# Attention and experts on one core: scatters in four parts and rounds in other places

## The chip, the cores and the metric

The kernel runs on one core of a Trainium2 chip. A core has five engines that run their own instruction streams: PE (TensorE, matrix products into the PSUM banks), DVE (VectorE), ACT (ScalarE), POOL (GpSimd) and SP (SyncE, which here only issues DMAs). They are ordered by semaphores alone. The metric is the device time of one launch in microseconds (us).

## The reference

The input x has 32 sequences of 512 tokens, 256 wide, in float32. A layer is attention with 16 heads of 16, a residual and a layer norm, then a mixture of 8 experts of which each token takes the best 2, a residual and a layer norm:

```python
qkv = (x @ w_qkv).reshape(b, s, 3, N_HEADS, HEAD_DIM)
q, k, v = jnp.moveaxis(qkv, 2, 0)
attn = jax.nn.softmax(jnp.einsum('bqhd,bkhd->bhqk', q, k) * SCALE, axis=-1)
out = jnp.einsum('bhqk,bkhd->bqhd', attn, v).reshape(b, s, d) @ w_proj + b_proj
x = _layernorm(x + out)
...
top_v, top_i = jax.lax.top_k(x @ Wg.T, K)
gates = jax.nn.softmax(top_v, axis=-1)
pos = jnp.cumsum(onehot, axis=0) - 1          # place of each token in its expert, at most cap
h = jnp.einsum('ecd,edf->ecf', exp_batches, W1); inp, gate = jnp.split(h, 2, axis=-1)
exp_out = jnp.einsum('eci,eid->ecd', jax.nn.gelu(inp, approximate=False) * gate, W2)
x = _layernorm(x + segment_sum(gate-weighted exp_out))
```

## The kernel before

One program does three stages. In the first, an iteration `b` from -1 to 33 works on several sequences at once: the scores of sequence b, the projections to q, k and v of sequence b+1 (`xT`, `qk0` to `qk3`, `v0`, `v1`), the output projection and the norm of sequence b-1 (`oT`, `proj0`, `proj1`) and the routing of sequence b-2 (`x1T`, `logit`, `logitT`, `place`). In the second, units of 512 or 256 expert rows go through two products, and results are added to `x1` in HBM by indirect DMAs. The third normalises the result.

An iteration has 16 cells of 4 pairs. A pair is two matmuls of the scores of one head and one block of tokens: `rows`, whose maxima DVE takes (`reduction`), and `cols`, which ACT turns into exponentials. The four heads of a group make a section of 16 pairs (cells 0 to 3, 4 to 7, and so on; a place such as (2, 14) is pair 14 of section 2, so pair 2 of cell 11). "pv" multiplies the exponentials by v into a bank of its own. Everything else on PE is a round. The table `ORDER` (lines 59 to 76) says where in its cell each round stands, and all of PE, ACT and DVE follow it. Pairs and rounds take seven PSUM banks in turn (`BANKS`, `TURNS`): a pair takes two turns, the rounds in `HALVED` two and the others one, and each turn waits until the turn seven before it is emptied. The rounds in `HALVED` use half of the array's rows at a time, as the pairs do; the other rounds and "pv" use all of them.

DVE's small steps stand at places in two tables in its `body`: `route` (the top two experts, their numbers, `hot`, `lead`, gates, `pos`, `over`) and `norm` (statistics of `y`). After pair 11 of each section DVE makes the reciprocal for `turn`.

POOL has its own order in its `body` (lines 761 to 803): `split_x`, which makes `x_t_hi` and `x_t_lo` for `qk` and `v`; `normalise(g)`, which scales a group's output after `turn`; `split_qk(n)`, which adds the halves of a q or k block and splits it; `count_experts`; `add_values(n)`; `find_slots`, which ends in `row`'s last columns and the slot numbers; `scatter`, eight indirect DMAs that write the rows of sequence b-2 into the expert table in HBM; then the deviation and the four normalised rows of sequence b-1, which `x1T` of the next iteration reads; `normalise(0)`, `add_values(1)`, and the residual with its bias (`xb`). ACT may empty `qk2` only after `split_qk(0)`, and `qk3` after `split_qk(1)`, since they share buffers.

SP, in its order: for each section the 12 loads of a group of q and k into `stack`, the maxima of a group into `stack` (from `peak_rows`), at section 0 the store of x1, at section 3 the load of x of sequence b+2, and in the first ten iterations two blank fills of the expert table for each section (`s_fill`). One more blank block is issued at b == 10, section 3; from there on `scatter` waits for all of them (`FILLED`). In the last iteration SP loads the first units after the scatter of sequence n_seq - 3 has landed.

Of the kernel before, what the change touches and what calls it, by code (L numbers as in the profile page):

```python
# [17 lines left out]
P = 128  # L18
TILES = 4
SEQ = P * TILES  # L20
DIM = 256
KT = DIM // P
# [16 lines left out]
TOPK = 2  # L39
# [20 lines left out]
    [0, 1, 2, "pv", 3, "xT", "x1T"],  # L60
    [0, 1, "pv", 2, 3],
    [0, "logit", "turn1", 1, 2, 3, "pv"],
    ["peak3", 0, 1, "qk0", 2, 3, "pv"],
    [0, 1, "qk1", 2, 3, "pv", "logitT"],
    [0, 1, 2, "pv", 3, "peak0"],
    [0, 1, 2, "turn2", "pv", 3],
    [0, "qk2", 1, 2, 3, "pv"],
    [0, 1, "qk3", 2, 3, "pv"],
    [0, 1, "v0", 2, 3, "pv"],
    [0, 1, 2, "turn3", 3, "peak1", "pv"],  # L70
    ["place", 0, 1, "oT", "pv", 2, 3],
# [227 lines left out]
def attention_and_experts(nc, x, w_qkv, w_proj, b_proj, w_gate, w1, w2, x1_dram, table):  # L299
# [12 lines left out]
    with ExitStack() as ctx:  # L312
# [201 lines left out]
        def _(sp):  # L514
# [31 lines left out]
            def body(it):  # L546
# [3 lines left out]
                for s in range(4):  # L550
# [49 lines left out]
                    if s == 3 and it.known and b == per:  # L600
                        sp.dma_start(table_rows[EXPERTS * per], blank[:].rearrange("p t c -> p (t c)")).then_inc(s_fill, 16)
# [24 lines left out]
        def _(pool):  # L626
# [45 lines left out]
            def body(it):  # L672
                b = it.b

                def add_values(n):
                    wait_emptied(pool, s_free, it.emptied(f"v{n}"))
                    values = v[(it.odd + 1) % 2][:, 2 * n:2 * n + 2, :, 0:HD]
                    pool.tensor_tensor(values, values, v_part[:].rearrange("p (t h d) -> p t h d", t=2, h=HEADS),
                                       ALU.add).then_inc(s_v, 1)

                def split_x():
                    for n in range(KT):
# [6 lines left out]
                def split_qk(n):  # L689
                    par = (it.odd + 1) % 2  # L690
# [22 lines left out]
                def count_experts():  # L713

                    pool.wait_ge(s_route, (b - 2) * ROUTE + HOT)
# [9 lines left out]
                def find_slots():  # L725
                    wait_emptied(pool, s_free, it.emptied("place"))
# [25 lines left out]
                def scatter():  # L752
                    pool.wait_ge(s_token, b - 1)
                    pool.wait_ge(s_fill, (b - 1) * (16 * EXPERTS) if it.filling else FILLED)
                    settle(pool, s_waited_pool)
                    for k in range(TOPK):
                        for t in range(TILES):
                            c = k * TILES + t
                            pool.indirect_dma_start(  # L759
                                table, bass.IndirectOffsetOnAxis(ap=slot[:, c:c + 1], axis=0), row[it.odd][:, t, :], None,  # L760
                                bounds_check=EXPERTS * cap - 1, oob_is_err=False).then_inc(s_scatter, 16)

                if it.on(1) and b >= 0:
                    split_x()
                normalise(1)
                if it.on(1) and b >= 0:
# [5 lines left out]
                if it.on(1) and b >= 0:  # L772
                    split_qk(2)
                    split_qk(3)
                if it.on(1):
                    add_values(0)
                normalise(3)
                if it.on(-2):
                    find_slots()
                    scatter()  # L780
                if it.on(-1):
                    pool.wait_ge(s_bn, 8 * b)
                    settle(pool, s_waited_pool)
                    pool.tensor_scalar(var_eps[:], mv[:, :, 1], EPS, None, ALU.add).then_inc(s_pool, 1)
                    pool.wait_ge(s_pool, 2 * b - 1)
                    pool.tensor_tensor(rstd[:], var_eps[:], half[:], ALU.pow).then_inc(s_pool, 1)
                    pool.wait_ge(s_pool, 2 * b)
                    wait(pool, s_scatter, (b - 2) * (16 * TOPK * TILES))
                    wait(pool, s_y, (b - 2) * 16)
                    settle(pool, s_waited_pool)  # L790
                    for t in range(0 if it.known and b == n_seq else TILES):
                        pool.tensor_scalar(row[1 - it.odd][:, t, 0:DIM], y[:, t, :], mv[:, t, 0:1], rstd[:, t:t + 1],
                                           ALU.subtract, ALU.mult).then_inc(s_x1, 1)
                normalise(0)
                if it.on(1):
                    add_values(1)
                if it.on(1):
                    pool.wait_ge(s_x[1 - it.odd], it.pairs(1))
                    if it.on(-1):
                        wait_emptied(pool, s_free, it.emptied("proj1"))  # L800
                    pool.tensor_tensor(xb[(it.odd + 1) % 2][:], xs[1 - it.odd],
                                       bias[:].rearrange("p (a c) -> p a c", a=1).to_broadcast([P, TILES, DIM]),
                                       ALU.add).then_inc(s_xb, 1)
# [243 lines left out]
        def _(act):  # L1047
# [55 lines left out]
            def body(it):  # L1103
# [81 lines left out]
                if it.last():  # L1185
# [38 lines left out]
        def _(dve):  # L1224
# [304 lines left out]
            def body(it):  # L1529
# [96 lines left out]
                def route_gates(n):  # L1626

                    if n == 0:
# [104 lines left out]
                for kind, where, which in STEPS:  # L1733
                    if kind == "pair":
# [5 lines left out]
                        if which == 11 and it.on(-1 if where < 3 else 0):  # L1740
                            turn(f"turn{(where + 1) % 4}", (where + 1) % 4)
# [183 lines left out]
```

## Time and profile before

| | us |
|---|---|
| median of 3 runs | 3198.0 (3197.28 to 3198.33) |
| the profiled execution | 3197.97 |
| its span | 3196.2 |
| mean granted clock of TensorE | 0.968 |
| PE, DVE, ACT, POOL busy in the span | 2954.4, 2440.1, 2209.5, 1771.9 |

The span is the time from the first to the last instruction of the profiled execution; busy is the time in which an engine worked. The end of a matmul is modelled, so PE's busy time says less than the distance between starts. A wait is put down to what came last.

### The profile page before, as it was taken

To read this page: it belongs to the slowest core of one execution; us is meant where nothing else is said; L and a number is where in the kernel's file an instruction comes from. 1 tells how busy PE (TensorE), PEld (TensorE's weight loads), DVE (VectorE), ACT (ScalarE), POOL (GpSimd) and SP (SyncE) were. 2 spreads that over 40 slices of the span, in tenths; PEclk is the share of its full clock that TensorE was granted. 3 is DMA by queue.
4 is the path that set the end of the run, shared out by engine and by line. 5 is a ranking of instruction groups with operands and counts; after the bars stand their busy time and mean duration, and the time that the engine had idled before them with its cause. 6 is when DMAs were issued, how large, how long until landed. Compare 5 with 4: busy or idle time off the path is not lost. (4 is left out here: it accounts for less than half of the span.)

```text
span 3196.2 us, 63612 instructions
## 1 busy us (share of the span) xinstructions
PE 2954.4 (92%) x21037; PEld 1919.7 (60%) x21037; DVE 2440.1 (76%) x5277; ACT 2209.5 (69%) x4282; POOL 1771.9 (55%) x2036
## 2 busy tenths in 40 slices
PE   7999999979999999999999979999999999999940
PEld 4454544534444544445454438888888888888840
DVE  7888888868887888888888757767766677676758
ACT  3888888868887888888888765666665566566620
POOL 4567677657676776767767444333433433433343
PEclk8999999989999999999999999999999999999975
DMA  3555555433333333333333347878877877778759
GB/s 117 157 165 173 173 166 175 126 88 100 83 108 85 96 100 85 106 90 98 100 82 106 82 111 143 177 150 168 164 152 149 162 161 164 157 157 162 154 139 315
DMA packets 412530, 435.23 MB, mean 136 GB/s; under 512 B 223017, under 2 KB 313521, under 8 KB 412209
## 3 DMA queue, kind: packets, MB, share of 16 engines
q1 hardware_dynamic: 356144, 346.36, 43.8%
q0 software_dynamic: 51168, 67.68, 10.2%
q10 hardware_dynamic: 4896, 17.17, 1.4%
q8 instruction: 169, 2.77, 0.4%
q14 instruction: 153, 1.25, 0.1%
HBM read 183.93 MB, written 146.15 MB: 103 GB/s over the span
## 5 line engine op out<-in xcount | busy, mean ns | idle before, releaser
L1650 DVE TENSOR_REDUCE peak<-ps 128x1 f32<-128x512 f32 x2048 | 1321.8, 682 | 295.9 <-PE ps L996 290.3
L1168 ACT ACTIVATE probs<-ps 128x512 f32<-128x512 f32 x2048 | 1109.4, 619 | 187.0 <-PE ps L1006 179.0
L1006 PE MATMUL ps<-stack 50*128 50x512 f32 x2048 | 727.2, 440 | 5.6 <-DVE peak L1650 2.2
L996 PE MATMUL ps<-stack 48*128 48x512 f32 x2048 | 719.9, 437 | 6.3 <-DVE peak L1650 3.0
L996 PEld LDWEIGHTS ps<-stack 48*128 48x128 f32 x2048 | 335.4, 188 | 421.7 <-issue 255.6
L1024 PE MATMUL ps<-probs,v 128*17 128x512 f32 x4096 | 542.3, 601 | 1.1 <-ACT probs L1168 1.1
L668 POOL DMA_INDIRECT x<-o,out_token x144 | 231.2, 1605 | 370.4 <-ACT o L1077 331.1
L1470 DVE TENSOR_TENSOR v<-ps,v 128x512 f32<-128x512 f32 (+1 forms) x288 | 187.8, 656 | 305.8 <-ACT v L1063 305.3
L949 PE MATMUL ps<-w_buf,qk_hi 128*128 128x256 f32 x2160 | 386.9, 281 | 1.9 <-DVE qk_lo L1475 1.9
L668 POOL DMA_INDIRECT x<-y,out_token x126 | 201.7, 1601 | 324.6 <-ACT y L1077 196.5
L935 PE MATMUL ps<-x_t_hi,stack 128*128 128x512 f32 x1152 | 364.7, 398 | 9.0 <-DVE v L1470 7.0
L1006 PEld LDWEIGHTS ps<-stack 50*128 50x128 f32 x2048 | 330.8, 186 | 39.6 <-ACT qk L1107 14.6
L1063 ACT ACTIVATE v<-ps 128x512 f32<-128x512 f32 (+1 forms) x288 | 163.0, 571 | 266.9 <-PE ps L935 266.7
L949 PEld LDWEIGHTS ps<-w_buf,qk_hi 128*128 128x128 f32 x2160 | 335.2, 188 | 7.6 <-issue 2.1
L935 PE MATMUL ps<-w_qk_hi,stack 128*128 128x512 f32 (+1 forms) x1152 | 327.1, 370 | 8.3 <-DVE v L1470 5.3
L759 POOL DMA_INDIRECT expert_rows<-row,slot x256 | 256.1, 1000 | 123.4 <-issue 67.3
L949 PE MATMUL ps<-w_buf,qk_lo 128*128 128x256 f32 x1080 | 303.3, 281 | 0.0
L935 PEld LDWEIGHTS ps<-x_t_hi,stack 128*128 128x128 f32 x1152 | 213.7, 189 | 60.7 <-issue 8.6
L692 POOL TENSOR_TENSOR qk<-qk 128x512 f32<-128x512 f32 x124 | 159.2, 1284 | 145.9 <-ACT qk L1107 145.9
L935 PEld LDWEIGHTS ps<-w_qk_hi,stack 128*128 128x128 f32 x1152 | 206.4, 189 | 48.7 <-issue 5.7
L935 PE MATMUL ps<-x_t_lo,stack 128*128 128x512 f32 x576 | 228.2, 396 | 0.0
L1107 ACT COPY qk<-ps 128x512 f32<-128x512 f32 x256 | 137.5, 589 | 120.5 <-PE ps L871 113.8
(222 smaller groups left out, 5200.2 us busy)
## 6 DMA issues: line engine op xcount, KB each, us to landing
stack<-qk_hi SPq DMA_DIRECT2D x1020, 64.0 KB, 2.3
expert_rows<-blank SPq DMA_DIRECT2D x81, 520.0 KB, 4.1
xs<-in_L_ffn_W SPq DMA_DIRECT2D x144, 256.0 KB, 4.5
probs<-in_L_ffn_W SPq DMA_DIRECT2D x144, 256.0 KB, 4.4
probs<-in_L_ffn_W SPq DMA_DIRECT2D x72, 512.0 KB, 5.9
stack<-qk_lo SPq DMA_DIRECT2D x510, 64.0 KB, 2.3
qk<-expert_rows SPq DMA_DIRECT2D x168, 128.0 KB, 6.1
xs<-in_L_attn_x SPq DMA_DIRECT2D x32, 512.0 KB, 4.2
```

Source lines behind the costliest of these rows:

```text
L668: pool.indirect_dma_start(x1_dram, bass.IndirectOffsetOnAxis(ap=out_token[n % 2][:, t:t + 1], axis=0), out[n % 2][:, t, :], None, bounds_c ...
L692: pool.tensor_tensor(qk[n % 2][:, 0], qk[n % 2][:, 0], qk[n % 2][:, 1], ALU.add).then_inc(s_qk, 1)
L759: pool.indirect_dma_start(table, bass.IndirectOffsetOnAxis(ap=slot[:, c:c + 1], axis=0), row[it.odd][:, t, :], None, bounds_check=EXPERTS ...
L935: last = pe.matmul(ps_hid[f % 2][:, part, 0:cols(n)], w[n % 2][k][:, w_cols], xx[n % 2][:, k, 0:cols(n)], start=i == 0, stop=i == 3 * KT - 1)
L949: last = pe.matmul(ps_out[:, t, :], hh[n % 2][:, f, t * P:(t + 1) * P], w[n % 2][:, f, :], start=i == 0, stop=i == 3 * FT - 1)
L996: pe.matmul(ps[it.bank(("rows", n))][:], q_stack[s][part, h, t * P:(t + 1) * P], k_stack[s][part, h, :], start=True, stop=True).then_inc(s ...
L1006: pe.matmul(ps[it.bank(("cols", n))][:], k_stack[g][part, h, t * P:(t + 1) * P], q_stack[g][part, h, :], start=True, stop=True).then_inc(s ...
L1024: last = pe.matmul(ps_pv[32 * h:32 * h + HD + 1, :], v[par][:, t, HG * g + h, :], probs[:, (HG * t + h) % RING, :], start=t == 0, stop=t = ...
L1063: act.activation(act_in[f % 2][:, 0:cols(n)], ps_hid[f % 2][:, 0, 0:cols(n)], ACT.Gelu).then_inc(s_gelu, 1)
L1168: act.activation(probs[:, j % RING, :], ps[it.bank(("cols", s * UNITS + j))][:], ACT.Exp, scale=SCALE).then_inc(s_exp, 1)
L1470: dve.tensor_tensor(hid[f % 2][:, 0:cols(n)], ps_hid[f % 2][:, 1, 0:cols(n)], act_in[f % 2][:, 0:cols(n)], ALU.mult).then_inc(s_mul, 1)
L1650: dve.tensor_reduce(peak[s % 2][:, u:u + 1], ps[it.bank(("rows", n))][:], AX.X, ALU.max, negate=True).then_inc(s_max, 1)
```

## The change

`ORDER` places the rounds anew. The scatter of a sequence is issued an iteration later (`ago=3`), in four parts of two DMAs each, between the splits of q and k. On POOL `add_values(0)` and the residual (`add_bias`) move behind `find_slots`. DVE makes the reciprocal for `turn` at places of the table `TURNED`, and `route` and `norm` have new places. The last blank fill is issued at b == per - 1. In the last iteration but one (b == n_seq) no scatter stands ahead of `deviation`; in the last, the scatters of two sequences stand around the slots, ACT does `high_x(1)` after `empty("x1T")`, and DVE does `turn_rows(1)` and `low_x(1)` later.

```diff
 ORDER = [
-    [0, 1, 2, "pv", 3, "xT", "x1T"],
-    [0, 1, "pv", 2, 3],
-    [0, "logit", "turn1", 1, 2, 3, "pv"],
-    ["peak3", 0, 1, "qk0", 2, 3, "pv"],
-    [0, 1, "qk1", 2, 3, "pv", "logitT"],
-    [0, 1, 2, "pv", 3, "peak0"],
-    [0, 1, 2, "turn2", "pv", 3],
-    [0, "qk2", 1, 2, 3, "pv"],
+    [0, 1, "pv", 2, 3, "xT"],
+    ["x1T", 0, 1, "pv", 2, "turn1", 3],
+    [0, "peak3", 1, 2, 3, "pv"],
+    [0, 1, 2, "logit", "pv", 3],
+    [0, "qk0", 1, "qk1", 2, 3, "logitT", "pv"],
+    [0, 1, 2, "pv", "peak0", 3],
+    [0, 1, "turn2", 2, "pv", 3],
+    [0, 1, "qk2", 2, 3, "pv"],
     [0, 1, "qk3", 2, 3, "pv"],
     [0, 1, "v0", 2, 3, "pv"],
-    [0, 1, 2, "turn3", 3, "peak1", "pv"],
-    ["place", 0, 1, "oT", "pv", 2, 3],
-    [0, "proj0", 1, 2, 3, "pv"],
-    [0, 1, "proj1", 2, 3, "pv"],
-    [0, "turn0", 1, 2, 3, "pv"],
-    ["peak2", 0, 1, "v1", 2, 3, "pv"],
+    [0, "turn3", 1, 2, 3, "pv"],
+    ["peak1", 0, "place", 1, "oT", 2, "pv", 3],
+    [0, "proj0", 1, 2, "pv", 3],
+    [0, "proj1", 1, 2, 3, "pv"],
+    [0, 1, "turn0", 2, 3, "pv"],
+    ["peak2", 0, "v1", 1, 2, "pv", 3],
 ]
+TURNED = (15, 14, 10, 15)
+LEADS = (2, 2)
...
-                    if s == 3 and it.known and b == per:
+                    if s == 3 and it.known and b == per - 1:
...
-                def scatter():
-                    pool.wait_ge(s_token, b - 1)
-                    pool.wait_ge(s_fill, (b - 1) * (16 * EXPERTS) if it.filling else FILLED)
-                    settle(pool, s_waited_pool)
-                    for k in range(TOPK):
+                def scatter(part, ago=3):
+
+                    q = b - ago
+                    if 0 <= q < n_seq:
+                        if part == 0:
+                            pool.wait_ge(s_token, q + 1)
+                            pool.wait_ge(s_fill, (q + 1) * (16 * EXPERTS) if q + 2 < per else FILLED)
+                            settle(pool, s_waited_pool)
+                        for c in (2 * part, 2 * part + 1):
+                            pool.indirect_dma_start(
+                                table, bass.IndirectOffsetOnAxis(ap=slot[:, c:c + 1], axis=0),
+                                row[q % 2][:, c % TILES, :], None,
+                                bounds_check=EXPERTS * cap - 1, oob_is_err=False).then_inc(s_scatter, 16)
...
+                if it.known and b == n_seq:
+                    normalise(1)
+                    for part in range(4):
+                        scatter(part)
+                    count_experts()
+                    normalise(2)
+                    normalise(3)
+                    find_slots()
+                    deviation()
+                    return
+                if it.last():
+                    for part in range(4):
+                        scatter(part)
+                    count_experts()
+                    find_slots()
+                    for part in range(4):
+                        scatter(part, 2)
+                    return
+                split_x()
+                scatter(0)
+                split_qk(0)
                 normalise(1)
-                if it.on(1) and b >= 0:
-                    split_qk(0)
-                    split_qk(1)
-                if it.on(-2):
-                    count_experts()
+                scatter(1)
+                count_experts()
+                split_qk(1)
+                scatter(2)
                 normalise(2)
...
+                split_qk(2)
                 normalise(3)
...
+                split_qk(3)
+                scatter(3)
+                find_slots()
+                add_values(0)
+                add_bias()
+                deviation()
+                normal_rows()
                 normalise(0)
...
+                add_values(1)
...
                     high_x(0)
-                    high_x(1)
                     gelu(0, 0)
                     gelu(0, 1)
                     empty("x1T")
+                    high_x(1)
...
-                        if where == 2 and which == 4 and it.on(-2):
+                        if (where, which) == LEADS and it.on(-2):
...
-                norm = {(3, 4): (statistics, 0), (3, 5): (aggregates, 0),
-                        (3, 8): (statistics, 1), (3, 9): (aggregates, 1)}
+                norm = {(3, 4): (statistics, 0), (3, 7): (aggregates, 0), (3, 9): (statistics, 1), (3, 10): (aggregates, 1)}
...
-                route = {(1, 9): (route_experts,), (1, 10): (route_chosen,), (1, 11): (route_hot,),
-                         (1, 12): (route_lead,), (2, 6): (route_gates, 0), (2, 7): (route_gates, 1),
-                         (2, 13): (route_pos,), (2, 14): (route_over,)}
+                route = {(1, 8): (route_experts,), (1, 9): (route_chosen,), (1, 13): (route_hot,), (2, 1): (route_lead,),
+                        (2, 7): (route_gates, 0), (2, 11): (route_gates, 1), (3, 3): (route_pos,), (3, 4): (route_over,)}
...
                 if it.last():
-                    turn_rows(1)
-                    low_x(1)
                     product(0, 0)
                     product(0, 1)
+                    turn_rows(1)
                     low_h(0, 0)
                     low_h(0, 1)
                     product(0, 2)
+                    low_x(1)
...
-                        if which == 11 and it.on(-1 if where < 3 else 0):
+                        if which == TURNED[where] and it.on(-1 if where < 3 else 0):
```

## Rows read from the trace of the kernel before

**Rows 1.** Busy time by stretch: us, PE, PEld, DVE, ACT, POOL, clock, DMA share, GB/s

```profile
100.00:1600.00 1500.00, 1447.34 (x11693) 732.25 (x11689) 1229.87 (x2809) 1228.90 (x2509) 1050.62 (x1358) 0.99 0.41 119
668.00:676.00 8.00, 6.39 (x46) 2.95 (x46) 3.00 (x5) 3.75 (x8) 7.92 (x8) 0.58 0.01 3
```

**Rows 2.** Waits of PE, 100 to 1760 us: us in total, times, longest

```profile
PE ps L845 <- POOL row L792: 32.6, 25, 18.3
PE ps L871 <- POOL x_t_lo L686: 16.8, 25, 0.7
```

**Rows 3.** Timeline of POOL over one iteration: start, us, instruction, idle before

```profile
898.49 2.38 POOL L801 TENSOR_TENSOR xb<-xs,bias 128x1024 f32<-128x1024 f32 x1
...
907.74 1.29 POOL L692 TENSOR_TENSOR qk<-qk 128x512 f32<-128x512 f32 x1 [2.46 <-ACT qk L1107]
...
909.78 1.29 POOL L696 TENSOR_TENSOR qk_lo<-qk,qk_hi 128x512 fp32r<-128x512 f32 x1
...
936.70 1.13 POOL L759 DMA_INDIRECT expert_rows<-row,slot  x1 [0.93 <-POOL token L750]
938.13 0.97 POOL L759 DMA_INDIRECT expert_rows<-row,slot  x1 [0.30 <-issue]
...
954.97 2.37 POOL L801 TENSOR_TENSOR xb<-xs,bias 128x1024 f32<-128x1024 f32 x1
```

**Rows 4.** Timeline of POOL at three places

```profile
652.91 1.13 POOL L759 DMA_INDIRECT expert_rows<-row,slot  x1 [18.82 <-DMA expert_rows<-blank]
...
998.53 0.98 POOL L759 DMA_INDIRECT expert_rows<-row,slot  x1 [4.21 <-issue]
...
1908.76 1.04 POOL L786 TENSOR_TENSOR rstd<-var_eps,half 128x4 f32<-128x4 f32 x1
```

**Rows 5.** Timeline of PE: `qk0`, then cell 7 and parts of cell 8

```profile
961.31 0.50 PE L871 MATMUL ps<-x_t_hi,w_qk_hi 64*128 64x512 f32 x2 [0.69 <-POOL x_t_lo L686]
...
975.74 0.39 PE L996 MATMUL ps<-stack 48*128 48x512 f32 x1
...
975.98 0.39 PE L996 MATMUL ps<-stack 48*128 48x512 f32 x1
976.40 0.49 PE L1006 MATMUL ps<-stack 50*128 50x512 f32 x1
976.82 1.05 PE L1024 MATMUL ps<-probs,v 128*17 128x512 f32 x8
977.81 0.50 PE L996 MATMUL ps<-stack 48*128 48x512 f32 x1
...
978.15 0.39 PE L996 MATMUL ps<-stack 48*128 48x512 f32 x1
...
980.01 0.39 PE L996 MATMUL ps<-stack 48*128 48x512 f32 x1
980.33 1.05 PE L1024 MATMUL ps<-probs,v 128*17 128x512 f32 x8
```

**Rows 6.** Timeline of ACT from `v1` to cell 2

```profile
1066.81 0.59 ACT L1107 COPY v<-ps 128x512 f32<-128x512 f32 x1 [0.80 <-PE ps L884]
...
1071.13 2.32 ACT L1107 COPY x_t<-ps 128x512 f32<-128x512 f32 x4
1073.34 2.58 ACT L1168 ACTIVATE probs<-ps 128x512 f32<-128x512 f32 x5
```

**Rows 7.** Timeline of DVE, cells 5 and 6

```profile
1087.26 3.06 DVE L1650 TENSOR_REDUCE peak<-ps 128x1 f32<-128x512 f32 x5
```

**Rows 8.** Waits of PE, 1740 to 1990 us

```profile
PE ps L845 <- POOL row L792: 7.3, 3, 4.9
PE ps L845 <- DVE row L1766: 4.6, 1, 4.6
PE ps L935 <- DVE v L1470: 3.7, 2, 3.4
```

**Rows 9.** DMA issues on the page: KB each, median us from issue to landing

```profile
stack<-qk_hi SPq DMA_DIRECT2D x1020, 64.0 KB, 2.3
```

More of the change, by code:

```diff
@@ L675, in add_values @@
                 def add_values(n):
+                    if not it.on(1):
+                        return
                     wait_emptied(pool, s_free, it.emptied(f"v{n}"))
@@ L681, in split_x @@
                 def split_x():
-                    for n in range(KT):
+                    for n in range(KT if it.on(1) and b >= 0 else 0):
                         wait_emptied(pool, s_free, it.emptied("xT"))
@@ L689, in split_qk @@
                 def split_qk(n):
+                    if not it.on(1) or b < 0:
+                        return
                     par = (it.odd + 1) % 2
@@ L713, in count_experts @@
                 def count_experts():
+                    if not it.on(-2):
+                        return
                     pool.wait_ge(s_route, (b - 2) * ROUTE + HOT)
@@ L725, in find_slots @@
                 def find_slots():
+                    if not it.on(-2):
+                        return
                     wait_emptied(pool, s_free, it.emptied("place"))
@@ L750, in find_slots @@
                     pool.tensor_scalar(token[:], token[:], float(SEQ), None, ALU.add).then_inc(s_token, 1)
-                def scatter():
-                    pool.wait_ge(s_token, b - 1)
-                    pool.wait_ge(s_fill, (b - 1) * (16 * EXPERTS) if it.filling else FILLED)
-                    settle(pool, s_waited_pool)
-                    for k in range(TOPK):
-                        for t in range(TILES):
[L758 to L761, printed above, removed]
@@ L763, in body @@
-                if it.on(1) and b >= 0:
-                    split_x()
-                normalise(1)
-                if it.on(1) and b >= 0:
-                    split_qk(0)
-                    split_qk(1)
-                if it.on(-2):
-                    count_experts()
-                normalise(2)
[L772 to L776, printed above, removed]
-                normalise(3)
@@ L778, in body @@
[L778 to L793, printed above, removed]
@@ L794, in body @@
-                normalise(0)
[L795 to L803, printed above, removed]
+                def scatter(part, ago=3):
[10 more added lines that the diff above has]
+                                bounds_check=EXPERTS * cap - 1, oob_is_err=False).then_inc(s_scatter, 16)
@@ new lines, in deviation, with normal_rows @@
+                def deviation():
+                    if it.on(-1):
+                        pool.wait_ge(s_bn, 8 * b)
+                        settle(pool, s_waited_pool)
+                        pool.tensor_scalar(var_eps[:], mv[:, :, 1], EPS, None, ALU.add).then_inc(s_pool, 1)
+                        pool.wait_ge(s_pool, 2 * b - 1)
+                        pool.tensor_tensor(rstd[:], var_eps[:], half[:], ALU.pow).then_inc(s_pool, 1)
+                def normal_rows():
+                    if it.on(-1) and not (it.known and b == n_seq):
+                        pool.wait_ge(s_pool, 2 * b)
+                        wait(pool, s_scatter, (b - 2) * (16 * TOPK * TILES))
+                        wait(pool, s_y, (b - 2) * 16)
+                        settle(pool, s_waited_pool)
+                        for t in range(TILES):
+                            pool.tensor_scalar(row[1 - it.odd][:, t, 0:DIM], y[:, t, :], mv[:, t, 0:1], rstd[:, t:t + 1],
+                                               ALU.subtract, ALU.mult).then_inc(s_x1, 1)
@@ new lines, in add_bias @@
+                def add_bias():
+                    if it.on(1):
+                        pool.wait_ge(s_x[1 - it.odd], it.pairs(1))
+                        if it.on(-1):
+                            wait_emptied(pool, s_free, it.emptied("proj1"))
+                        pool.tensor_tensor(xb[(it.odd + 1) % 2][:], xs[1 - it.odd],
+                                           bias[:].rearrange("p (a c) -> p a c", a=1).to_broadcast([P, TILES, DIM]),
+                                           ALU.add).then_inc(s_xb, 1)
@@ new lines, in body @@
+                if it.known and b == n_seq:
[7 more added lines that the diff above has]
+                    deviation()
+                    return
+                if it.last():
[5 more added lines that the diff above has]
+                        scatter(part, 2)
+                    return
```

## The prediction

> **What bounds the kernel now.** I read the table of stretches first. In the attention stage (100 to 1600 us) PE is busy 1447 of 1500 us at full clock, DVE and ACT 1230 and 1229 (82%), POOL 1051 (70%) [rows 1]: PE sets the pace, two engines are close behind it, POOL has room on average. An iteration is read from one instruction that comes once in it: `add_bias` starts at 898.49 and at 954.97, so 56.5 us [rows 3]. Next the chain of waits of PE: almost all its idle time has two causes [rows 2]. The round `x1T` waits for POOL's normalised rows (32.6 us in 25 times, one of them 18.3), `qk0` waits for POOL's `x_t_lo` (16.8 us in 25 times, 0.7 at most). So POOL matters by its order: the eight scatters stand in front of `deviation` and the row normalisation, and `split_x` of the next iteration stands behind them.
>
> PE's own cost has to be read from starts, since ends are modelled [rows 5]. Pair to pair takes 0.24 us (975.74 to 975.98). A pair takes 0.32 when "pv" follows (980.01 to 980.33), "pv" 0.99, and the first pair after it 0.34 (977.81 to 978.15). Going from the halved kinds (pairs, xT, x1T, oT, qk, v) to the whole-array kinds (pv, turn, peak, logit, logitT, proj, place) costs about 0.09, going back about 0.10. The same rows hold a hidden wait that no idle column shows: pair 3 of cell 7 has its rows at 975.98, but its columns only at 976.40 and "pv" at 976.82, so some 0.5 us after what the pitch asks.
>
> The last reading is the other two engines. ACT runs from 1066.81 (the copies behind `v1`) to past 1076 with no idle mark: it copies four `x_t` halves in 2.32 us and then five exponentials in 2.58, a pitch of 0.49 [rows 6]. So around `xT` and `x1T` ACT is as late as PE. DVE does five reductions in 3.06, a pitch of 0.60, without a gap in cells 5 and 6 [rows 7].
>
> **The change, part by part.** *One-time stalls.* (a) The last blank DMA goes out an iteration earlier, and each scatter one later. POOL's first scatter of the iteration after the fill waited 18.82 us for it [rows 4], `x1T` 18.3 of that [rows 2], and PE then ran at a granted 0.58, mostly the lower level, for the next 8 us [rows 1], which I put at 1 us more. Now that landing has more than a whole iteration: -19. (b) Inside the scatters POOL stood still 4.21 us once, with no cause that the profile shows [rows 4]; a second such stop, in the last iterations, ends in an `x1T` wait of 4.9 [rows 8], the first in one like it. The scatters now lie in four places, three of them ahead of a wait for `qk0`, for `hot` or for `turn3`, so such a stop is mostly covered. Bounds 0 and -10; I take -7, as three of four places have cover. (c) Tail: `deviation` of the last sequence no longer stands behind eight scatters. Its `rstd` came at 1908.76 [rows 4], and `x1T` waited 4.6 us for rows made from it; then PE waited 3.7 for the product behind the first gelu [rows 8], because ACT's `high_x(1)` and DVE's `turn_rows(1)` stood ahead of it; both are moved back. -8.3, less up to 1 because the first expert rows now wait for scatters that come later. I take -8, bounds -4 and -12.
>
> *Each iteration.* (d) Mode changes. Counted over the order (cyclic), whole-array blocks between halved work are 22 before and 24 after (`turn1`, `place`, `turn2` and others stand alone; `logit` joins "pv", `peak0` joins "pv"). Two more blocks at 0.09 + 0.10 are +0.4. The Trainium skill (TensorEngine Tiling (Array Packing), Key Properties) says that changing the tiling mode drains TensorE. The rows agree, at about 0.1 us a change; if changes were free, this term would be 0 and the total 11 us less. (e) `qk0` moves from cell 3 to cell 4, by PE's pitches some 1.5 us later against `xT`, and `add_bias` (2.38 [rows 3]) no longer stands between the normalised rows and `split_x`, so that is done before `qk0` can start: -0.7 (0.69 of wait at 961.31 [rows 5]), -0.85 with the part that the modelled end hides. (f) The stretch from `v1` to the end of cell 2. PE's visible wait at `x1T`, without the long ones, is (32.6 - 18.3 - 4.2) / 23 = 0.44 [rows 2, 4], and a part as large is hidden by the modelled end, as at `qk0`. But ACT is as late. In the new order it must do two copies of v, twelve exponentials up to pair 0 of cell 2, the copy of pv, four `x_t` and one `pv_t` before the columns of pair 3 of cell 2 find a bank: 8 copies near 0.48 and 12 exponentials at 0.49 with 0.3 for the start are 10.0 us, where PE's pitches ask for 9.05 (an estimate from rows 5 and 6). So about as much is lost there again: -0.1, bounds -0.6 and +0.5. (g) Cells 5 to 8. `qk2` now stands two pairs into its cell, as `qk3` did, and the hidden 0.5 at "pv" goes; DVE's chain (five reductions at 0.60, `route_experts` earlier) makes `qk2` wait some 0.5 for banks instead. -0.2, bounds -0.8 and +0.5. (h) `count_experts` waits for `hot`, now placed in cell 7, and `split_qk(1)` stands behind it on POOL; ACT may empty `qk3` only after `split_qk(1)`. With the count (estimated 1.4) and the split (907.74 to 911.07, so 3.3 [rows 3]) behind `hot`, the split ends about 0.5 after `qk3` is ready. Most of that the seven banks take up: +0.2, bounds 0 and +0.8. (i) `peak1` goes from cell 10 to the head of cell 11, 3.3 us before the columns of cell 12 need its rows; a DMA into `stack` lands 2.3 us after issue [rows 9], and the transpose, copy and issue come before it, so 3.3 to 4.0: +0.15, bounds 0 and +0.7. (j) `oT` no longer runs into `normalise(3)` (`turn3` comes a pair after the start of cell 10), -0.2; `v1` with one pair before it instead of two, -0.1; the x load behind `peak2` with 0.3 us less to its use, +0.1.
>
> POOL itself: a scatter after an arithmetic operation starts after 0.93 us idle and takes 1.13, the next ones 0.30 + 0.97 [rows 3]. Four parts in place of one burst add 3 x (0.63 + 0.16) = 2.4 us to POOL, which has 30% free: nothing, as long as the waits above stay its slack. SP and ACT issue no other DMAs than before; SP still reaches the x1 store and the stack loads behind the same kinds of waits.
>
> Sum of each iteration: +0.4 - 0.85 - 0.1 - 0.2 + 0.2 + 0.15 - 0.2 = -0.6, so 55.9 instead of 56.5, over 28 full iterations -17. With -19, -7 and -8: -51. The profiled execution took 3198.0 us, 1.8 of it outside its span, and its time is the median of the three runs. 3198 - 51 = 3147.
>
> **The rivals.** *The gains are one-time only.* ACT at 82% and DVE at 82% are so near that each wait taken from PE comes back at a bank. For it: [rows 6, 7]; against it: `qk0`'s 0.85 lies where ACT idles behind a long round. Then only -34 is left: 3164. *The waits really go.* With (f) to (i) at their good ends the sum of an iteration is +0.4 - 0.85 - 0.6 - 0.8 - 0.2 = -2.05; at three quarters of that, 28 x 1.5 = 42: 3122. For it: PE is the busiest engine by far [rows 1]; against it the same two groups. *Slower.* One chain is new and tight: `turn3` in cell 10, DVE's reciprocal, `normalise(3)`, `split_qk(3)`, a scatter part, `hot_pos`, and then `route_pos` on DVE, which stands in front of the reduction of pair 3 of cell 12. From `turn3` to `hot_pos` I estimate 2.3 + 0.6 + 3.3 + 3.3 + 0.5 = 10.0 us (split and scatter part from rows 3); by PE's pitches and the rounds between DVE reaches `route_pos` at about 9.7, and pair 3 gives it work from 10.2. If POOL is late there, 64 reductions an iteration queue behind one tiny one. Each us late costs 28 us; it decides from 1.8 us (the 51 forecast); at 2.5 late the time is 3147 + 70 = 3217. *Nothing changes* would need the stall in the fill to stay; the wait is on a landing that is now issued a full iteration earlier, so I give that no weight of its own.
>
> **Chances.** Forecast (3147, own range 3130 to 3160) 0.52; one-time gains only (3160 to 3185) 0.26; larger (3105 to 3130) 0.12; slower or back at the old time 0.10. About 0.2% (6.4 us) is what a measurement of this kernel tells from no change. Faster by more than that 0.90, within it 0.04, slower 0.06. The range leaves out the slow rival and the best part of the large one: 3118 to 3178.
>
> **What would show it.** After: no wait of POOL for a blank DMA above 1 us and no iteration near 75 us; the `qk0` wait of PE gone; `add_bias` to `add_bias` at about 55.9; PE's wait at `x1T` small, with ACT still without idle marks from `v1` to cell 2; `x1T` of the last sequence without a wait on DVE's row, and the first unit's hidden blocks closed up. Wrong would be: a period at or above 56.5 (then the next waits are on `peak` or `probs`, or on DVE in cell 12), a DVE idle before `pos`, or the stop of 4 us that ends in a PE wait again.

## The result, and the profile after

The changed kernel takes 3177.8 us (median of four runs, 3176.4 to 3178.3) against 3198.2 for the kernel before: ratio 0.9933, 95% interval 0.9916 to 0.995. It is faster, by 20 us where 51 were forecast, and the forecast's range (3118 to 3178) holds the time only just. The span fell from 3196.2 to 3174.7.

The one-time stalls went as forecast. Waits of PE, 100 to 1760 us (what waited, us in total, times, longest):

```profile
PE ps L1062 <- ACT probs L1206: 10.7, 29, 0.4
PE ps L1044 <- DVE peak L1686: 10.3, 28, 0.4
PE ps L883 <- POOL row L791: 5.9, 20, 0.3
PE ps L909 <- DVE peak L1686: 5.8, 29, 0.4
```

Against [rows 2] the long wait of `x1T` for `row` is gone, and so is `qk0`'s wait for `x_t_lo`. In their place stand three waits that come once in each iteration: "pv" (L1062) for an exponential, the columns of a pair (L1044) and `qk2` (L909) for a bank that DVE empties. The period didn't fall. The timeline of POOL, two iterations:

```profile
1105.99 2.38 POOL L800 TENSOR_TENSOR xb<-xs,bias 128x1024 f32<-128x1024 f32 x1
1162.74 2.38 POOL L800 TENSOR_TENSOR xb<-xs,bias 128x1024 f32<-128x1024 f32 x1
```

56.75 us from one `add_bias` to the next, where [rows 3] have 56.5 and 55.9 was forecast. The row of the attention stage (us, PE, PEld, DVE, ACT, POOL, clock, DMA share, GB/s):

```profile
100.00:1600.00 1500.00, 1467.35 (x11803) 759.23 (x11803) 1249.41 (x2832) 1246.51 (x2532) 1054.51 (x1366) 1.00 0.42 119
```

PE does 11803 matmuls in these 1500 us where [rows 1] show 11693, 0.9% more, as the two stalls lay in that stretch; DVE and ACT are 20 and 18 us busier than in [rows 1], POOL 4. The timeline of POOL at three places shows the stop that [rows 4] had, now under cover, and the earlier `rstd` of the last sequence (1908.76 in [rows 4]):

```profile
1012.80 0.99 POOL L771 DMA_INDIRECT expert_rows<-row,slot  x1 [3.33 <-issue]
1015.02 1.28 POOL L698 TENSOR_TENSOR qk<-qk 128x512 f32<-128x512 f32 x1 [1.23 <-ACT qk L1145]
...
1890.58 1.04 POOL L782 TENSOR_TENSOR rstd<-var_eps,half 128x4 f32<-128x4 f32 x1
```

After the stop POOL still waits 1.23 us for ACT's copy of `qk0`: it cost nothing, and that iteration takes 56.7. Of the waits from 1720 to 1990 us, those of `x1T` for DVE's row and of the first expert products in [rows 8] are gone, the others stay:

```profile
PE ps L973 <- DVE stack L1499: 3.0, 1, 3.0
PE ps L883 <- POOL row L791: 2.5, 3, 1.4
```

Adding up starts of iterations: the one with the fill stall 75.5 to 56.7 (-18.8), the one with the stop 61.7 to 56.7 (-5.0), the last with all its pairs, b == 31, 59.5 to 55.4 (-4.1), everything behind that iteration -8.2. That is -36.1 of the span, and the difference is only -21.5: the beginning (+2.4) and the 29 other iterations (+12.2) lost 14.6. Of that, 8.4 us lie in the first eleven iterations (626.5 us for 618.0), 0.8 each, where the later ones lose 0.2. So the question is what the new order loses in each iteration.

Steps of PE from start to start, median over iterations 13 to 30 (a plain pair to "pv" takes 0.33, to `qk` 0.23):

| step | before | after |
|---|---|---|
| to `qk0` | 1.09 | 0.23 |
| `xT` to `x1T` | 1.26 | 0.96 |
| to "pv" of cell 0 | 0.33 | 0.77 |
| cell 2, last three steps up to "pv" | 1.07 | 1.52 |
| to `qk2` | 0.24 | 0.91 |
| to "pv" of cell 7 | 0.86 | 0.36 |
| to "pv" of cell 8 | 0.33 | 1.19 |

`qk0` gave the 0.86 that was forecast. The largest loss, 0.86, is in cell 8. There the timelines of PE, DVE, POOL and ACT read, in the changed kernel:

```profile
1142.08 0.62 PE L1034 MATMUL ps<-stack 48*128 48x512 f32 x2
1143.09 0.50 PE L1044 MATMUL ps<-stack 50*128 50x512 f32 x1 [0.39 <-DVE peak L1686]
1143.52 1.05 PE L1062 MATMUL ps<-probs,v 128*17 128x512 f32 x8
```

```profile
1140.64 0.69 DVE L1686 TENSOR_REDUCE peak<-ps 128x1 f32<-128x512 f32 x1 [0.25 <-PE ps L1034]
1141.25 1.19 DVE L1643 TENSOR_TENSOR lead<-top 128x4 f32<-128x4 f32 x1
1142.36 0.68 DVE L1686 TENSOR_REDUCE peak<-ps 128x1 f32<-128x512 f32 x1
```

```profile
1141.11 1.30 POOL L702 TENSOR_TENSOR qk_lo<-qk,qk_hi 128x512 fp32r<-128x512 f32 x1
```

```profile
1142.44 1.07 ACT L1145 COPY qk<-ps 128x512 f32<-128x512 f32 x2 [0.59 <-POOL qk_lo L702]
```

Two things come late at once. ACT's copy of `qk3` waits 0.59 for `split_qk(1)`, which is what the prediction had priced. And DVE's `lead`, a difference of four numbers a partition, takes 1.19 us and not 0.10; it starts 0.14 after POOL's subtraction and ends 0.03 after it. The reduction behind it empties the bank that the columns of pair 3 take seven turns later. The rows of the tile, before and after, say that this is so in every iteration (ns, least, median, most):

```profile
L1605 DVE TENSOR_TENSOR lead<-top x32: 98/102/157, 164.2 to 1929.6; 128x4 f32<-128x4 f32 x32
```

```profile
L1643 DVE TENSOR_TENSOR lead<-top x32: 100/1155/1187, 173.5 to 1907.1; 128x4 f32<-128x4 f32 x32
```

No view of waits names POOL here. A held instruction is only longer; what follows it is put down to DVE.

### The profile page after: what moved, and what is told of

It reads as the page before. It is cut to its first block and busy times, and to the rows that moved or that the text cites. A ratio compares the mean times of both kernels' runs of the same rounds, so it can differ in the third digit from the quotient of the medians.

```text
span 3174.7 us, 63611 instructions
## 1 busy us (share of the span) xinstructions
PE 2963.6 (93%) x21037; PEld 1938.4 (61%) x21037; DVE 2448.6 (77%) x5277; ACT 2217.4 (70%) x4282; POOL 1772.0 (56%) x2036
## 3 DMA queue, kind: packets, MB, share of 16 engines
q0 software_dynamic: 51168, 67.68, 10.3%
## 5 line engine op out<-in xcount | busy, mean ns | idle before, releaser
L1044 PE MATMUL ps<-stack 50*128 50x512 f32 x2048 | 768.0, 446 | 12.8 <-DVE peak L1686 11.9
L1034 PE MATMUL ps<-stack 48*128 48x512 f32 x2048 | 744.8, 442 | 6.6 <-DVE peak L1686 3.3
L1062 PE MATMUL ps<-probs,v 128*17 128x512 f32 x4096 | 541.8, 601 | 12.9 <-ACT probs L1206 12.9
L1044 PEld LDWEIGHTS ps<-stack 50*128 50x128 f32 x2048 | 340.5, 185 | 56.0 <-DVE peak L1686 36.3
L973 PE MATMUL ps<-w_qk_lo,stack 128*128 128x512 f32 (+1 forms) x576 | 211.8, 368 | 0.0
```

The lines of the kernel that those rows point to most:

```text
L973: last = pe.matmul(ps_hid[f % 2][:, part, 0:cols(n)], w[n % 2][k][:, w_cols], xx[n % 2][:, k, 0:cols(n)], start=i == 0, stop=i == 3 * KT - 1)
L1034: pe.matmul(ps[it.bank(("rows", n))][:], q_stack[s][part, h, t * P:(t + 1) * P], k_stack[s][part, h, :], start=True, stop=True).then_inc(s ...
L1044: pe.matmul(ps[it.bank(("cols", n))][:], k_stack[g][part, h, t * P:(t + 1) * P], q_stack[g][part, h, :], start=True, stop=True).then_inc(s ...
L1062: last = pe.matmul(ps_pv[32 * h:32 * h + HD + 1, :], v[par][:, t, HG * g + h, :], probs[:, (HG * t + h) % RING, :], start=t == 0, stop=t = ...
```

## The experiments

Theories: the rewritten order loses (1) by particular places, each of which can be mended, or (2) because ACT and DVE are full, so that a wait that goes comes back at the next bank. For cell 8, `lead` against ACT's copy. Times are medians, with the ratio to the kernel before and its 95% interval; the kernel before took 3197.7 to 3201.1 beside these runs, so small differences are read from the ratios and from the iterations. The runs stand in the order in which they were made; from `experts_later` on they build on `lead_earlier`.

**Mends alone, in the old order** (`old_order_mends`).

```diff
-                    if s == 3 and it.known and b == per:
+                    if s == 3 and it.known and b == per - 1:
...
-                    scatter()
+                    if not (it.known and b == n_seq):
+                        scatter()
...
-                    high_x(1)
                     gelu(0, 0)
                     gelu(0, 1)
                     empty("x1T")
+                    high_x(1)
```

At b == n_seq the scatters follow `rstd`, and DVE's `turn_rows(1)` and `low_x(1)` move as in the changed kernel.

> The kernel before with its old order and its burst of eight scatters, and only three mends that act once: the last blank block issued at b == per - 1, the deviation of the last sequence ahead of its scatters, and the tail's splits of the second unit later. Theory 1 (the mends gave all of the gain and the new steady order costs a little): the iteration with the 18.8 us wait falls from 75.5 to 56.5 or less, the last ones lose 8 us, and the time is near 3171 (27 below the kernel before), so below the changed kernel's 3177.8. Theory 2 (the order written anew brings at least part of the gain itself): 3182 or more, above the changed kernel.

3170.2 us, ratio 0.9909 (0.9895 to 0.9924): theory 1 of this run. The period stays at 56.5 and the stall is gone. The wait of `qk0` is still there, and three iterations still take 3 to 5 us longer: `xT` waited 2.3 us for the load of x in two of them, `x1T` 4.4 behind POOL's scatters in the last.

```profile
PE ps L874 <- POOL x_t_lo L686: 16.5, 25, 0.7
PE ps L848 <- POOL row L795: 13.3, 23, 1.8
PE ps L848 <- DMA xs<-in_L_attn_x: 7.6, 9, 2.3
```

So in the changed kernel all the gain, and more, came from the mends; the rest of the change cost some 7 us. The two 95% intervals overlap (0.9895 to 0.9924 and 0.9916 to 0.995), so the 7 us are uncertain; the times themselves don't (3175.6 at most against 3176.4 at least).

**"pv" of cell 15 behind its last pair** (`pv15_last`).

```diff
-    ["peak2", 0, "v1", 1, 2, "pv", 3],
+    ["peak2", 0, "v1", 1, 2, 3, "pv"],
```

> The changed kernel with one round moved by one pair: in cell 15 the last pair stands ahead of "pv" again, so that the exponential which "pv" of cell 0 needs is three pairs old and not two. Theory 1 (that distance makes "pv" of cell 0 wait): the step to "pv" of cell 0 falls from 0.77 to near 0.33, the iteration from 56.70 to about 56.3, the time to about 3166. Theory 2 (ACT is full there, and a wait that goes comes back at the next bank): "pv" of cell 0 falls, but cells 1 and 2 rise by as much, iteration 56.6 to 56.7, time 3175 to 3178.

3175.6 us, 0.9924 (0.9911 to 0.9937), iteration 56.8. "pv" of cell 0 fell to 0.32, but the step to "pv" of cell 15 rose from 0.33 to 0.86. Theory 2 here: ACT is the limit from `v1` on, and the wait only changes its place.

**split_qk(1) ahead of the count** (`split1_first`).

```diff
                 normalise(1)
+                split_qk(1)
                 scatter(1)
                 count_experts()
-                split_qk(1)
                 scatter(2)
```

> The changed kernel with one step moved on POOL: split_qk(1) stands ahead of the second scatter part and of count_experts, so that it no longer waits for hot. Theory 1 (ACT's copy of qk3, and "pv" of cell 8 behind it, waits for that split): the step to "pv" of cell 8 falls from 1.19 to near 0.33, the iteration from 56.70 to about 55.9, the time to about 3153. Theory 2 (DVE and ACT are full in cells 5 to 9 and the wait comes back as waits for banks): the iteration falls by 0.3 at most, time 3169 or more.

3195.3 us, 0.9985 (0.9975 to 0.9996), iteration 57.5: worse than either expected. "pv" of cell 8 fell to 0.70 only, as `lead` was still long (0.67), and the order of POOL now met other steps of DVE: `chosen` (median 163 ns in the changed kernel), and a `peak_parts` copy took 1.41 us in the mean of 27 iterations.

```profile
L1631 DVE CAST chosen<-top_i x32: 161/654/666, 163.7 to 1924.5; 128x8 f32<-128x8 uint32 x32
```

Cells 7 and 9 lost 0.49 and 0.75. And `lead` met no subtraction here but a scatter: 25 of 27 in 100 to 1760 us started 0.31 to 0.33 us into one of its DMAs and ended 25 ns after it. DVE and POOL:

```profile
1035.06 0.68 DVE L1643 TENSOR_TENSOR lead<-top 128x4 f32<-128x4 f32 x1
```

```profile
1034.74 0.97 POOL L771 DMA_INDIRECT expert_rows<-row,slot  x1 [0.30 <-issue]
```

This is where the first explanation, the copy of `qk3` alone, fell.

**Two whole-array blocks fewer** (`two_blocks_fewer`).

```diff
-    [0, 1, "turn2", 2, "pv", 3],
+    [0, 1, 2, "turn2", "pv", 3],
...
-    [0, 1, "turn0", 2, 3, "pv"],
+    [0, 1, 2, 3, "turn0", "pv"],
```

> The changed kernel with turn2 and turn0 moved next to "pv" of their cells, so that 22 whole-array blocks stand between halved work and not 24, as in the kernel before. Theory 1 (each block costs 0.09 and 0.10 us of PE): iteration 56.70 to about 56.3, time about 3167. Theory 2 (these cells wait for DVE or ACT anyway, so the drains are hidden): iteration 56.6 to 56.75, time 3175 to 3179.

3230.4 us, 1.009 (1.0077 to 1.0103), iteration 58.7: both wrong. Cells 6 and 14 lost 0.4 and 0.6, as the rounds themselves now came late for their banks, and cell 1 lost 0.97. There one `peak_parts` subtraction in each of 27 iterations took 1.20 us, ending 0.03 after POOL's `v` addition. So a mode change can't be priced with a round that changes its bank; the run says nothing on it.

**lead next to hot** (`lead_earlier`).

```diff
-                route = {(1, 8): (route_experts,), (1, 9): (route_chosen,), (1, 13): (route_hot,), (2, 1): (route_lead,),
+                route = {(1, 8): (route_experts,), (1, 9): (route_chosen,), (1, 13): (route_hot,), (1, 14): (route_lead,),
```

> The changed kernel with one DVE step moved: lead (a difference of two small SBUF tiles) at (1, 14), next behind hot, and not at (2, 1). There it took 1.16 us instead of 0.10 and ended with POOL's subtraction of split_qk(1), and the reduction behind it empties the bank that pair 3 of cell 8 waits for. Theory 1 (that blocked step makes the wait at "pv" of cell 8): lead back near 0.1 us, the step to "pv" of cell 8 from 1.19 to near 0.45, iteration 56.70 to about 56.0, time about 3157. Theory 2 (ACT's copy of qk3, late behind split_qk(1), makes it): the step stays above 1.0, iteration 56.6 or more, time 3174 or more.

3149.7 us, 0.9838 (0.9822 to 0.9854), iteration 55.9: theory 1, and the fastest kernel of all. `lead` takes 0.16, the step to "pv" of cell 8 is 0.33, and no other cell changes by more than 0.04. POOL and ACT do the same in the same places: ACT's copy of `qk3` still waits 0.54 for `split_qk(1)`, and it costs PE nothing.

```profile
L1643 DVE TENSOR_TENSOR lead<-top x32: 150/157/160, 169.8 to 1881.3; 128x4 f32<-128x4 f32 x32
```

```profile
1127.74 1.07 ACT L1145 COPY qk<-ps 128x512 f32<-128x512 f32 x2 [0.54 <-POOL qk_lo L702]
```

```profile
1127.40 0.62 PE L1034 MATMUL ps<-stack 48*128 48x512 f32 x2
1127.63 0.40 PE L1044 MATMUL ps<-stack 50*128 50x512 f32 x1
1127.96 1.05 PE L1062 MATMUL ps<-probs,v 128*17 128x512 f32 x8
```

```profile
PE ps L1062 <- ACT probs L1206: 10.7, 29, 0.4
PE ps L909 <- DVE peak L1686: 6.0, 30, 0.4
PE ps L883 <- POOL row L791: 5.8, 20, 0.3
```

Of the four groups of waits shown above, the one of L1044 for DVE (10.3 us) is gone and the three others are what they were.

**hot earlier** (`hot_earlier`): `(1, 13): (route_hot,)` becomes `(1, 11): (route_hot,)`, and `lead` stays at (2, 1).

> The changed kernel with hot at (1, 11), two reductions earlier, and lead where it is. POOL then ends split_qk(1) 1.2 us earlier. Theory 1 (lead is blocked while POOL's subtraction runs): lead now starts about as POOL ends, so the step to "pv" of cell 8 falls too, by 0.4 to 0.75, time 3157 to 3166. Theory 2 (ACT's copy of qk3): the copy starts 0.6 us earlier without its wait, and the step falls by about 0.6, also about 3161. The two agree here; a rise would say that the small steps of DVE now meet another operation of POOL.

3161.8 us, 0.988 (0.986 to 0.9899), iteration 56.2. POOL's subtraction is over when `lead` starts (median 0.16), and the step falls to 0.33 without moving `lead`. `qk2` loses 0.14, as `hot` now stands ahead of the reduction that it waits for, and cell 9 loses 0.15. As expected it doesn't decide between the two.

**Statistics one pair earlier** (`norm_earlier`).

```diff
-(3, 9): (statistics, 1), (3, 10): (aggregates, 1)
+(3, 8): (statistics, 1), (3, 9): (aggregates, 1)
```

> The changed kernel with the second statistics and aggregates of y at (3, 8) and (3, 9), one pair earlier, where they stood before. POOL waits 1.18 us for them at the deviation, so the normalised rows come up to 0.6 us earlier. Theory 1 (the x1T wait is a loss of its own): the step to x1T falls from 0.96 to near 0.53, iteration to 56.3, time about 3166. Theory 2 (ACT is full from v1 to cell 2): x1T falls, but the steps in cells 1 and 2 rise by the same amount, iteration 56.65 to 56.75, time 3175 to 3180.

3202.6 us, 1.0002 (0.9991 to 1.0013), iteration 57.8: neither. `x1T` fell by 0.2 only, and cell 1 lost 1.05 in all. DVE and POOL there:

```profile
1299.42 0.17 DVE L1698 CAST peak_parts<-peak 128x16 fp32r<-128x16 f32 x1
...
1300.44 1.29 DVE L1701 TENSOR_TENSOR peak_parts<-peak,peak_parts 128x16 fp32r<-128x16 f32 x1
```

```profile
1298.75 1.21 POOL L791 TENSOR_SCALAR row<-y,mv,rstd 128x256 f32<-128x256 f32 x1
1299.94 0.61 POOL L710 TENSOR_TENSOR o<-pv_t,rsum 128x256 f32<-128x256 f32 x1
1300.52 1.18 POOL L682 TENSOR_TENSOR v<-v,v_part 128x512 f32<-128x512 f32 x1
```

The copy runs through POOL's `row` step in 0.17. The subtraction meets the end of `o`, doesn't get in between, and is held for all of `v`. Moving four small DVE steps by one pair cost 22 to 25 us (by the ratios, by the medians).

**Three whole-array blocks more** (`three_blocks_more`).

```diff
-    [0, 1, 2, "logit", "pv", 3],
+    [0, 1, 2, "logit", 3, "pv"],
...
-    [0, 1, 2, "pv", "peak0", 3],
+    [0, 1, 2, "peak0", 3, "pv"],
...
-    [0, 1, "turn0", 2, 3, "pv"],
+    [0, 1, "turn0", 2, "pv", 3],
```

> The changed kernel with "pv" alone moved by one pair in cells 3, 5 and 14, so that logit, peak0 and peak2 no longer stand next to it: 27 whole-array blocks and not 24. "pv" has a bank of its own, so the pairs and rounds keep their banks and their order. Theory 1 (a block costs 0.09 and 0.10 us of PE): iteration 56.70 to about 57.3, time about 3194. Theory 2 (the drains are hidden behind waits for banks): iteration up by 0.1 at most, time 3181 or less.

3212.2 us, 1.0035 (1.0021 to 1.0049), iteration 58.0; the total misses both, but its places can be read. Cells 14 and 15 lose 0.18, with no wait in them: the 0.09 and 0.10 of one block. Cells 3 and 4 lose 0.32, cells 5 and 6 lose 0.47, of which 0.22 is a longer step to "pv" (0.60 for 0.38). Cell 1 loses 0.44, again a held `peak_parts`.

**The experts' numbers later** (`experts_later`, on `lead_earlier`).

```diff
-                route = {(1, 8): (route_experts,), (1, 9): (route_chosen,), (1, 13): (route_hot,), (1, 14): (route_lead,),
+                route = {(1, 12): (route_experts,), (1, 13): (route_chosen,), (1, 14): (route_hot,), (1, 15): (route_lead,),
```

> The kernel with lead moved (3149.7), and the numbers of the experts (0.63 us of DVE) behind pair 11 of section 1 and not behind pair 7: route_experts, chosen, hot and lead at (1, 12) to (1, 15). qk2 waits for the bank that the reduction of pair 11 empties, so that reduction comes 0.63 us earlier; hot comes one reduction later. Theory 1 (DVE's backlog at qk2 is a loss of its own): the step to qk2 falls from 0.91 to near 0.3, iteration 55.9 to about 55.3, time about 3133. Theory 2 (split_qk(1), now 0.6 us later, or lead under POOL's next two-input operation gives it back in cells 7 to 9): iteration 55.8 to 56.5, time 3147 to 3165.

3179.7 us, 0.9945 (0.9932 to 0.9957), iteration 56.9, above the range of theory 2. `qk2` gained only 0.12, and cell 9 lost 1.07 against `lead_earlier` (its pair 1 at 1.06 for 0.34, `v0` at 0.50 for 0.24), while cell 8 stayed good. Behind a `hot` that is one reduction later stands all of POOL's `split_qk(1)`; cell 9's pair 1 takes a bank of `qk3`. So the chain that the prediction had priced exists, and it has no 0.6 us to spare; that the lateness of the copy and not of DVE makes these two steps is read from the turns, not tested.

**Statistics and peak_parts both earlier** (`norm_peaks_earlier`, on `lead_earlier`): the edit of `norm_earlier`, and

```diff
-                        if which in (1, 2):
-                            peaks(where, which - 1)
+                        first = 1 if where else 0
+                        if which in (first, first + 1):
+                            peaks(where, which - first)
```

> The kernel with lead moved, the second statistics and aggregates of y one pair earlier, and in section 0 the two small steps that make peak_parts one pair earlier as well, so that they don't meet POOL's two-input operations behind the normalised rows (there the second took 1.26 us in 25 iterations). Theory 1 (the loss with the earlier statistics was that meeting alone): peak_parts back at 0.17 us, the steps to pair 1 and "pv" of cell 1 back at 0.32 and 0.35, x1T at 0.75, iteration 55.7, time about 3144. Theory 2 (the earlier rows of POOL cost something else too, or ACT takes the gain back): iteration at or above 55.9, time 3149 or more.

3156.1 us, 0.9862 (0.9847 to 0.9876), iteration 56.0. The held subtraction is gone, and with it the loss of cell 1, so the meeting was what `norm_earlier` had paid for. But `x1T` at 0.68 for 0.95 brings no time: `xT`, "pv" of cell 1 and cell 15 rise by 0.11, 0.08 and 0.11. From `v1` to cell 2 theory 2 holds, as in `pv15_last`.

**Scatters in one burst** (`one_burst`, on `lead_earlier`).

```diff
                 split_x()
-                scatter(0)
+                for part in range(4):
+                    scatter(part)
                 split_qk(0)
                 normalise(1)
-                scatter(1)
                 count_experts()
                 split_qk(1)
-                scatter(2)
...
                 split_qk(3)
-                scatter(3)
                 find_slots()
```

> The kernel with lead moved, and the eight scatters issued in one burst ahead of split_qk(0), at the place of the first part. POOL waits 4.3 us there and the burst adds 7.8, so split_qk(0) and normalise(1) end 3.5 us later. Theory 1 (the four places matter): normalise(1) then ends about 2 us after turn2 is ready, ACT stops at the copy of turn2, iteration 57 or more, time 3180 or more. Theory 2 (POOL's free 30% takes it): iteration 55.9 to 56.1, time 3149 to 3156.

3179.4 us, 0.9945 (0.9933 to 0.9958), iteration 56.8: the places matter. What was expected behind it was wrong: PE's only wait behind ACT's copy of `turn2` is the single one below. The loss is in cell 9 (0.81, `v0` waiting for exponentials), and a `peak_parts` subtraction is held for 1.12 us in 27 iterations; which part of it is due to the later POOL and which to the held step was not separated. The stop of POOL that came in the same iteration of the changed kernel is now uncovered: that iteration takes 60.6.

```profile
PE ps L920 <- ACT probs L1204: 15.8, 28, 0.6
...
PE ps L1032 <- ACT pv_t L1143: 2.1, 1, 2.1
```

```profile
1011.56 0.98 POOL L771 DMA_INDIRECT expert_rows<-row,slot  x1 [3.33 <-issue]
```

**lead once more, at its place in the changed kernel** (`lead_twice`, on `lead_earlier`).

```diff
+                def lead_again():
+                    dve.tensor_tensor(again[:], top[:, :, 1], top[:, :, 0], ALU.subtract)
...
-(1, 14): (route_lead,),
+(1, 14): (route_lead,), (2, 1): (lead_again,),
```

> The kernel with lead moved to (1, 14), and the same difference of two SBUF tiles taken once more at (2, 1), into a tile that nobody reads. Nothing waits for it. Theory 1 (an operation of DVE that reads and writes SBUF is held at that place while POOL's two-input subtraction runs, and the reductions behind it come late): it takes 1.15 us and ends with POOL's subtraction, "pv" of cell 8 goes back to 1.19, iteration 56.7, time about 3177. Theory 2 (moving lead helped because ACT's exponential of lead, or the chain to the gates, no longer waits for it): nothing waits for the copy, so the iteration stays at 55.9 to 56.0 and the time at 3150 to 3153.

3173.2 us, 0.992 (0.9904 to 0.9935), iteration 56.7, "pv" of cell 8 at 1.19: theory 1. A step that nobody waits for brings the whole loss of an iteration back, in cell 8 alone, and the wait of the columns with it (800 to 1700 us):

```profile
L1648 DVE TENSOR_TENSOR again<-top x31: 100/1171/1185, 170.9 to 1863.8; 128x4 f32<-128x4 f32 x31
```

```profile
PE ps L1045 <- DVE peak L1691: 5.4, 15, 0.4
```

In 29 of its 31 executions it ends 20 to 26 ns after POOL's subtraction.

## Why the prediction missed

The one-time terms were right: (a) -18.8 for -19, (b) -5.0 for -7, and for (c), forecast at -8, -8.2 behind iteration 31 and -4.1 in it, part of which is the second stop. `one_burst` shows that the cover of (b) is the places' doing.

Each iteration was forecast at -0.6 and came out at +0.2. The step that failed is where the moves on DVE were costed: (h) priced the chain from `hot` to ACT's copy at +0.2, and the move of `lead` from (1, 12) to (2, 1) was given no price at all. It costs 0.86 us an iteration, all of it in cell 8, shown by moving it alone and by putting a copy back, and 28 us in the run (3177.8 to 3149.7). Term (h) itself measured nothing: with `lead` moved, the copy comes 0.54 late as priced and the step is plain. Without the held step the period is 55.9 and the time 3149.7, where the prediction had 55.9 and 3147. That agreement is partly luck, as the other terms erred both ways:

- (e) -0.85: -0.86. Right, and the argument with it.
- (d) +0.4 for two blocks: 0.18 for one where nothing waits (`three_blocks_more`). Right in size.
- (f) -0.1, bounds -0.6 and +0.5: `x1T` gave 0.30, but "pv" of cell 0 took 0.44 and the last steps of cell 2 0.45, so about +0.6, at the edge of the bound or just outside. The prediction did name ACT as the limit; it overlooked that "pv" of cell 0 now stands two pairs behind the exponential that it needs. `pv15_last` and `norm_peaks_earlier` show that a wait taken away there comes back.
- (g) -0.2: "pv" of cell 7 gave 0.50 and `qk2` took 0.67, and cell 6 gave 0.26; with the steps behind `qk2`, which took 0.06, that is near 0.0 in all. Within its bounds.
- (i) +0.15: no wait of cell 12 for the maxima is left in the waits, 0. (j) -0.2: about -0.5, as the steps to `oT` and on to the next one fell from 0.44 and 0.64 to 0.34 and 0.47, and `v1` and the pair behind it gave 0.27.

With the held step these readings add up to about +0.5 where +0.2 was measured. The step behind `qk0`, 1.39 for 1.50, which no term names, gives 0.1 of the difference; the rest is not placed.

The rival "gains are one-time only" (3164) came nearest among the cases, for a reason that it didn't have: it put the loss on full engines, and most of it was one held instruction. The slow rival's chain to `hot_pos` never showed: `pos` takes 0.21 us without a wait in the changed kernel. The early iterations were in no term: the first pair comes 2.4 us later, the second iteration is 2.5 us longer, and in `lead_earlier` the first eleven take 617.5 us where the kernel before took 618.0, though 0.6 each was to be gained. The gain at the end hides that in the total. What makes it was not tested.

## What to carry to other kernels

When a small DVE step on SBUF tiles is moved, look up which operation POOL runs at its new place: under an addition or subtraction of two SBUF tiles the step can last as long as that operation does, and in these runs so it did under POOL's cast and within its scatters; the reductions right behind it are late. Whether that costs anything depends on the bank that they empty: in the kernel before and in `lead_earlier` a `peak_parts` copy is held in 29 iterations (0.72 and 0.57 us in the median), and in `lead_earlier` its cell has no step over the plain pitch. It shows in no wait, only in the duration, so compare the least and the median duration of each small step before and after. And a mend of a stall that comes once is best timed alone, without the rewrite around it: here it was worth more than the whole change.

## What the runs showed of the hardware

Over these traces, 100 to 1760 us, `lead` started under POOL's `qk_lo` subtraction took 1.17 us (median of 139) and ended 22 ns after it; `chosen` 0.65 for 0.16, `e_sum` 0.69 for 0.16, each ending 27 ns after that subtraction, and `carry` 0.60, 20 ns after POOL's `qk` addition. The reciprocal for `turn` was never held (0.244 us under POOL's `qk` addition too, 253 times), nor were the statistics, the aggregates and the maxima. The Trainium skill (SBUF — State Buffer, SBUF: two separate sides) says that DVE and GpSimd share a pair of ports under an exclusive lock, so that the one that starts second is blocked for the whole instruction, for DVE operations in a two-port mode or, against a GpSimd operation that reads SBUF, with two SBUF inputs. The traces agree for POOL's large two-input operations, and for its cast of `qk_hi`, which has one input: a `peak_parts` copy under it in `experts_later` took 0.35 us for 0.16 in 28 of 28 cases and ended 28 ns after it.

Other operations of POOL held DVE in part. A scatter held `lead` in `split1_first` (0.67 us), while 28 that started earlier in a scatter's DMA in `hot_earlier` ran through. For POOL's `row` step, with one tensor from SBUF, the traces mostly don't agree with that rule: of 461 `peak_parts` steps that started with 0.2 us or more of it left, 343 took 0.21 us or less, and the 118 others 0.29 to 0.49. What sets these apart was not tested.

POOL also stops twice inside its scatters in each of the 14 traces, for 3.3 to 4.2 us at 980 to 1040 us and for 2.9 to 4.0 us at 1780 to 1870 us, in whatever order the scatters stand; what it is stays open.
